# Selective scan: convolution accumulated in PSUM, state updated in one pass, fewer and wider products

**Trace summary.** The page is one execution under the profiler, slowest core; times in us unless marked ns, Lnnn a source line. Parts: engine busy times, 40 slices in busy tenths (PEclk is TensorE's granted clock), DMA queues, the critical chain, the costliest instruction groups (busy, mean ns, idle before and its releaser), DMA issues. The chain is left out here.

```text
span 1451.4 us, 34894 instructions
## 1 busy us (share of the span) xinstructions
PE 1149.2 (79%) x9904; PEld 822.2 (57%) x9905; DVE 1052.6 (73%) x2300; ACT 837.2 (58%) x1983; POOL 631.5 (44%) x718
## 2 busy tenths in 40 slices
PE   4667777857599999363699898989998676999990
PEld 3356666745599999232233333333343655999990
DVE  4499999776566667584988898988990465666665
ACT  4454554553366666352178787877888434666660
POOL 0067877832477777102022222222222224777770
PEclk9689999967799999666599999999999787999995
DMA  4000000016011111376112112121110160111116
GB/s 110 0 1 2 0 0 1 1 44 233 17 51 51 52 51 49 96 229 189 26 24 39 36 26 48 25 48 26 26 25 3 44 233 17 51 51 51 51 49 181
DMA packets 81379, 81.92 MB, mean 56 GB/s; under 512 B 15890, under 2 KB 65682, under 8 KB 81270
## 3 DMA queue, kind: packets, MB, share of 16 engines
q1 hardware_dynamic: 67318, 58.50, 14.6%
q0 software_dynamic: 9728, 19.94, 4.6%
q10 hardware_dynamic: 4224, 2.10, 0.5%
HBM read 51.20 MB, written 29.23 MB: 55 GB/s over the span
## 5 line engine op out<-in xcount | busy, mean ns | idle before, releaser
L2063 DVE TENSOR_REDUCE ag_cand<-ag_pM 128x8 f32<-128x1024 f32 (+2 forms) x288 | 339.2, 1221 | 48.4 <-PE ag_pM L1890 22.6
L2019 ACT ACTIVATE ag_Pt<-ag_pS 128x512 f32<-128x512 f32 x576 | 309.3, 601 | 83.9 <-PE ag_pS L1908 78.0
L1882 PE MATMUL ag_pM<-a_k,a_q 48*128 48x128 bf16 (+3 forms) x1152 | 174.3, 292 | 30.4 <-DMA a_k<-qk_parts 18.2
L1908 PE MATMUL ag_pS<-a_q,a_k 51*128 51x512 bf16 (+3 forms) x768 | 188.5, 337 | 10.2 <-issue 9.2
L1948 PE MATMUL ag_pO<-ag_Pt,a_vg 128*32 128x256 f32 (+2 forms) x2304 | 181.1, 398 | 0.4 <-POOL ag_Pt L1837 0.4
L1837 POOL TENSOR_SCALAR_AFFINE_SELECT ag_Pt<-ag_Pt 128x512 f32<-128x512 f32 (+1 forms) x96 | 75.7, 789 | 230.9 <-ACT ag_Pt L2019 229.6
L710 POOL DMA_INDIRECT f_xg<-h_rows,f_source x152 | 147.3, 969 | 61.1 <-issue 32.3
L1908 PEld LDWEIGHTS ag_pS<-a_q,a_k 51*128 51x128 bf16 x768 | 56.6, 95 | 139.1 <-ACT ag_Pt L2019 112.1
L1882 PEld LDWEIGHTS ag_pM<-a_k,a_q 48*128 48x128 bf16 x1152 | 65.2, 98 | 53.6 <-DVE ag_cand L2063 29.4
L1353 DVE SCALAR_TENSOR_TENSOR f2e_act_r<-f2e_pA,f2e_w,f2e_gl 128x128 f32<-128x128 f32 x228 | 66.0, 345 | 35.9 <-ACT f2e_gl L1313 35.8
L1225 POOL DMA_INDIRECT results<-f1e_yb,f_row x76 | 75.4, 993 | 33.5 <-issue 20.4
(11 more groups left out here) (345 smaller groups left out, 2764.5 us busy)
## 6 DMA issues: line engine op xcount, KB each, us to landing
f_W<-in_We SPq DMA_DIRECT2D x8, 1152.0 KB, 10.4
qk_parts<-aq_part SPq DMA_DIRECT2D x16, 384.0 KB, 2.9
a_q<-qk_parts SPq DMA_DIRECT2D x32, 192.0 KB, 3.7
a_k<-qk_parts SPq DMA_DIRECT2D x32, 192.0 KB, 4.3
f_We<-in_We SPq DMA_DIRECT2D x8, 576.0 KB, 11.2
aq_back<-results SPq DMA_DIRECT2D x16, 256.0 KB, 3.1
qk_parts<-aq_part SPq DMA_DIRECT2D x16, 256.0 KB, 3.5
st_back<-results SPq DMA_DIRECT2D x16, 256.0 KB, 5.7
```

What stands on the lines that cost most here:

```text
L1882: t = nc.tensor.matmul(pM[p][:, r, at * P:(at + count) * P], q[s][rows, j, qt * P:(qt + 1) * P], k[s][rows, j, first * P:(first + count) * ...
L1908: return nc.tensor.matmul(out[:, at * P:at * P + n], k[s][lanes, j, kt * P:(kt + 1) * P], q[s][lanes, j, tiles.start * P:tiles.stop * P], ...
L2019: nc.scalar.activation(Pt[u % UNIT_SLOTS][:, r, :], pS[slot][:], ACT.Exp, scale=SCALE).then_inc(s_taken, 1)
L2063: nc.vector.tensor_reduce(out, src, AX, ALU.max).then_inc(m_taken, 1)
```

**Starting point.**

| | us |
|---|---|
| median of 3 runs | 1464.84 (1452.68 to 1465.88) |
| profiled execution, its own time | 1453.18 |
| its span | 1451.4 |
| busy: PE / DVE / ACT / POOL | 1149.2 / 1052.6 / 837.2 / 631.5 |
| the scan's steps, approximately | 75 to 292 |
| busy from 150 to 180 us: PE / DVE / ACT / POOL | 24.23 / 28.07 / 16.15 / 23.81 |

**Reference program.**

```python
xBC = silu(causal_depthwise_conv(xBC, conv_w, conv_b))   # 512 channels, 4 taps
x, Bm, Cm = xBC[..., :256], xBC[..., 256:384], xBC[..., 384:]
dt = softplus(dt + dt_bias); A = -exp(A_log)
# for each token, 4 heads of 64, state 128:
h = h * exp(dt * A) + (dt * x) * B
y = h @ C
y = y + D * x
y = y * silu(z)
y = y * rsqrt(mean(y * y) + eps) * norm_w
out = y @ W_out.T
```

**Change tried.** The input product goes to two PSUM buffers. ScalarE copies it to pre, which now holds two chunks side by side, so that an even chunk's end is the odd chunk's history; for an odd chunk ScalarE also copies the last three columns to the front for the next chunk. ScalarE then writes the first tap with the bias over pX, and VectorE adds the other three from PSUM to PSUM, the last one into acc. The state is updated by four operations, one for each head, each with a multiply and an add. The segment sums take one product of 512 columns with the mask as weights instead of four with the mask as the moving side. GpSimd's three products of x become one. The transposes of y and the output product share one PSUM buffer and one semaphore, and the copies wait once.

```diff
-        pX = ps("pX", [P, NB, P])
-        pP = ps("pP", [P, 512])
+        pX = [ps(f"pX{i}", [P, NB, P]) for i in range(2)]
...
             def in_proj(item):
-                pe.wait_ge(pre_ready, index(item))
+                pe.wait_ge(conv_tap, less(index(item), 1) * HIST)
...
-                for h in range(SSM_HEADS):
-                    t = nc.tensor.matmul(pD[:, h, :], ma[:, k, h, :], sh.le[:], start=True, stop=True)
-                t.then_inc(decay_psum, 1)
+                nc.tensor.matmul(pD[:], sh.gt[:], ma[:, k, :, :], start=True, stop=True).then_inc(decay_psum, 1)
...
             def back(unit):
                 pe.wait_ge(m_ready, q + 1)
-                pe.wait_ge(xscaled, q * 3 + 1)
+                pe.wait_ge(xscaled, q + 1)
...
             def pre_copy(item):
-                act.wait_ge(hist_ready, j + 1)
-                nc.scalar.copy(pre[:, m, :, HIST:], pX[:]).then_inc(pre_ready, 1)
+                act.wait_ge(conv_tap, less(j, CONV_CHUNKS - 1) * HIST)
+                if odd:
+                    act.wait_ge(hist_clear, 1)
+                    nc.scalar.copy(pre[:, m, :, 0:HIST], pX[m % 2][:, :, P - HIST:])
+                nc.scalar.copy(pre[:, m, :, HIST + odd * P:HIST + (odd + 1) * P], pX[m % 2][:]).then_inc(pre_ready, 1)
+                act.wait_ge(pre_ready, j + 1)
+                nc.scalar.activation(pX[m % 2][:], pX[m % 2][:], ACT.Identity, scale=sh.conv_w[:, m, TAPS - 1:],
+                                     bias=sh.conv_b[:, m:m + 1]).then_inc(first_tap, 1)
...
-                    if k == 0:
+                    if k == 1:
                         dve.wait_ge(pre_ready, j + 1)
+                        dve.wait_ge(first_tap, j + 1)
+                    else:
+                        dve.wait_ge(conv_tap, j * HIST + k - 1)
+                    out = pX[m % 2][:]
+                    if k == HIST:
                         dve.wait_ge(xs_ready, less(j, CONV_CHUNKS - 1))
-                        op = nc.vector.tensor_scalar(acc[:, m, :, :], src, w, sh.conv_b[:, m:m + 1], ALU.mult, ALU.add)
-                    else:
-                        dve.wait_ge(conv_tap, j * TAPS + k)
-                        op = nc.vector.scalar_tensor_tensor(acc[:, m, :, :], src, w, acc[:, m, :, :], ALU.mult, ALU.add)
-                    op.then_inc(conv_tap, 1)
+                        out = acc[:, m, :, :]
+                    nc.vector.scalar_tensor_tensor(out, src, sh.conv_w[:, m, TAPS - 1 - k:TAPS - k], pX[m % 2][:], ALU.mult,
+                                                   ALU.add).then_inc(conv_tap, 1)
...
-            def history(item):
-                nc.vector.tensor_copy(pre[:, m, :, 0:HIST], pre[:, m, :, P:P + HIST]).then_inc(hist_ready, 1)
...
-            def decayed_state(unit):
-                nc.vector.tensor_tensor(Hd[:, k, :, :], H[:, b, :, :], scalars(sh.exp_last, b, n), ALU.mult).then_inc(hd_ready, 1)
...
-                nc.vector.tensor_tensor(H[:, b, :, :], Hd[:, k, :, :], heads(pS[:, 0:D_INNER]), ALU.add).then_inc(h_ready, 1)
+                for h in range(SSM_HEADS):
+                    t = nc.vector.scalar_tensor_tensor(H[:, b, h, :], H[:, b, h, :],
+                                                       kept[:, b, ds(n, 1), h:h + 1].rearrange("p a h -> p (a h)"),
+                                                       heads(pS[:, 0:D_INNER])[:, h, :], ALU.mult, ALU.add)
+                t.then_inc(h_ready, 1)
...
-                for stage, d in ((tap(0), item), (decayed_state, 0), (tap(1), item), (from_state, -BACK), (tap(2), item),
-                                 (next_state, -BACK), (tap(3), item), (output, -BACK), (causal, 0), (history, item),
-                                 (scores, 0)):
+                for stage, d in ((tap(1), item), (from_state, -BACK), (tap(2), item), (next_state, -BACK), (tap(3), item),
+                                 (output, -BACK), (causal, 0), (scores, 0)):
...
-                nc.gpsimd.tensor_tensor(xdt[:, k, :, :], x, scalars(sh.dt, b, n), ALU.mult).then_inc(xscaled, 1)
-                nc.gpsimd.tensor_tensor(xw[:, k, :, :], x, scalars(sh.w_state, b, n), ALU.mult).then_inc(xscaled, 1)
-                nc.gpsimd.tensor_tensor(xD[:, k, :, :], x, spread(sh.Dskip[:], HEADDIM), ALU.mult).then_inc(xscaled, 1)
+                x = heads(xB[:, k, 0:D_INNER]).unsqueeze(1).broadcast_to([P, XS_FORMS, SSM_HEADS, HEADDIM])
+                form = sh.coef[:].rearrange("p (b c) f h -> p b c f h", b=NB)[:, b, ds(n, 1), :, :]
+                nc.gpsimd.tensor_tensor(xf[:, k, :, :, :], x, spread(form.rearrange("p a f h -> p (a f) h"), HEADDIM),
+                                        ALU.mult).then_inc(xscaled, 1)
```

More of the change, by code:

```diff
@@ L30 @@
 HIST = TAPS - 1
+XS_FORMS = 3
 class Shared:
@@ L129, in mamba_inputs @@
         A_neg = sb("A_neg", [P, SSM_HEADS])
+        Dskip = sb("Dskip", [P, SSM_HEADS])
         dtx = sb("dtx", [P, TILES, SSM_HEADS])
@@ L172, in _ @@
                 sp.dma_start(dst[:], args[name]).then_inc(w_in, 16)
-            for dst, name in ((dt_bias, "dt_bias"), (A_neg, "A_log"), (sh.Dskip, "D")):
+            for dst, name in ((dt_bias, "dt_bias"), (A_neg, "A_log"), (Dskip, "D")):
                 sp.dma_start(dst[:], args[name].partition_broadcast(P)).then_inc(w_in, 16)
@@ L200, in _ @@
                     normalise_rows(nc, dve, X, h, s, n, mean, rstd, h_ready)
-            x = dtx[:].rearrange("p t h -> p (t h)")
+            dt, w_state = sh.coef[:, :, 0, :], sh.coef[:, :, 1, :]
             dve.wait_ge(dt_ready, STEPS)
@@ L222, in _ @@
             dve.wait_ge(sp_dve, 8)
-            nc.vector.scalar_tensor_tensor(sh.dt[:].rearrange("p t h -> p (t h)"), x, 0.0, sp_l[:],
+            nc.vector.scalar_tensor_tensor(dt, dtx[:], 0.0, sp_l[:].rearrange("p (t h) -> p t h", h=SSM_HEADS),
                                            ALU.max, ALU.add).then_inc(sp_dve, 1)
@@ L226, in _ @@
             dve.wait_ge(sp_act, 4)
-            nc.vector.scalar_tensor_tensor(sh.a[:], sh.dt[:], -1.0,
+            nc.vector.scalar_tensor_tensor(sh.a[:], dt, -1.0,
                                            A_neg[:].unsqueeze(1).broadcast_to([P, TILES, SSM_HEADS]),
@@ L230, in _ @@
             dve.wait_ge(cum_exp, 3)
-            nc.vector.tensor_tensor(sh.w_state[:], sh.w_state[:], sh.dt[:], ALU.mult).then_inc(sp_dve, 1)
+            nc.vector.tensor_tensor(w_state, w_state, dt, ALU.mult).then_inc(sp_dve, 1)
             nc.vector.tensor_copy(sh.ident_bf[:], sh.ident[:]).then_inc(sp_dve, 1)
-            dve.wait_ge(sp_dve, 12)
+            nc.vector.tensor_copy(sh.coef[:, :, 2, :], Dskip[:].unsqueeze(1).broadcast_to([P, TILES, SSM_HEADS])).then_inc(sp_dve, 1)
+            dve.wait_ge(sp_dve, 13)
         @block.scalar
@@ L258, in _ @@
             nc.scalar.activation(A_neg[:], A_neg[:], ACT.Exp).then_inc(sp_act, 1)
-            for k, dst in enumerate((sh.exp_cum, sh.w_state, sh.exp_last)):
+            for k, dst in enumerate((sh.exp_cum[:], sh.coef[:, :, 1, :], sh.exp_last[:])):
                 act.wait_ge(cum_psum, k + 1)
-                nc.scalar.activation(dst[:].rearrange("p t h -> p (t h)"), pCum[k][:, 0:TILES * SSM_HEADS],
+                nc.scalar.activation(dst, pCum[k][:, 0:TILES * SSM_HEADS].rearrange("p (t h) -> p t h", h=SSM_HEADS),
                                      ACT.Exp).then_inc(cum_exp, 1)
@@ L300, in mamba_scan @@
         NB = BATCH
-        pre = sb("pre", [P, CONV_CHUNKS, NB, HIST + P])
+        pre = sb("pre", [P, CONV_CHUNKS, NB, HIST + 2 * P])
         acc = sb("acc", [P, CONV_CHUNKS, NB, P])
@@ L308, in mamba_scan @@
         M = sb("M", [P, 2, SSM_HEADS, P])
-        xdt = sb("xdt", [P, 2, SSM_HEADS, HEADDIM])
-        xw = sb("xw", [P, 2, SSM_HEADS, HEADDIM])
-        xD = sb("xD", [P, 2, SSM_HEADS, HEADDIM])
+        xf = sb("xf", [P, 2, XS_FORMS, SSM_HEADS, HEADDIM])
+        xdt, xw, xD = xf[:, :, 0], xf[:, :, 1], xf[:, :, 2]
         H = sb("H", [P, NB, SSM_HEADS, HEADDIM])
-        Hd = sb("Hd", [P, 2, SSM_HEADS, HEADDIM])
         y1 = sb("y1", [P, 2, SSM_HEADS, HEADDIM])
@@ L336, in mamba_scan @@
         conv_tap = sem("conv_tap")
-        hist_ready = sem("hist_ready")
+        hist_clear = sem("hist_clear")
+        first_tap = sem("first_tap")
         xs_ready = sem("xs_ready")
@@ L348, in mamba_scan @@
         state_psum = sem("state_psum")
-        hd_ready = sem("hd_ready")
         h_ready = sem("h_ready")
@@ L356, in mamba_scan @@
         ssq_ready = sem("ssq_ready")
-        yT_psum = sem("yT_psum")
+        out_psum = sem("out_psum")
         yT_ready = sem("yT_ready")
-        proj_psum = sem("proj_psum")
         proj_ready = sem("proj_ready")
@@ L407, in in_proj @@
                 n, m, _ = item
-                pe.wait_ge(pre_ready, index(item))
+                pe.wait_ge(conv_tap, less(index(item), 1) * HIST)
                 rhs = hT4[:, :, ds(n, 1), :].rearrange("p b c t -> p b (c t)")
-                nc.tensor.matmul(pX[:], sh.W_inT[:, W_CONV + m * P:W_CONV + (m + 1) * P], rhs,
```

(103 more changed lines are left out.)

3 lines of the change are left out of this document (removed).

**Estimate beforehand.** The prediction took a loop through all engines to replace VectorE as the scan's bound. +5 us for 27 units, +4 for the tail, about 6 saved at first and 4 off the before median gave 1464 us, range 1438 to 1488.

**Outcome.** New time over old: 1.0156, so slower.

| | before | changed |
|---|---|---|
| median, us | 1461.87 (1452.68 to 1465.88, 4 runs) | 1482.53 (1480.99 to 1483.64, 4 runs) |
| ratio, 95% interval | | 1.0156 (1.012 to 1.0193) |
| profiled execution: time / span, us | 1453.18 / 1451.4 | 1483.64 / 1481.9 |

What follows compares the result with a forecast made beforehand.

Steps and rivals of the forecast that it cites:

- VectorE stops being the bound: VectorE in the scan: needs about 4.7 us for a unit instead of 7.2 and no longer paces it.
- A loop through all engines: In the scan, between successive pY products: paces it instead of VectorE, at 6.9 to 7.0 us for a unit.
- the Silu blocks: ScalarE's Silu work in the scan: pushes the loop's unit to some 7.1 us.
- The terms themselves: Loop: tail unit 4.4 to 4.8 us, input product 1.0, first tap 0.65, TensorE's start 2.15 after xB, formerly 1.3.
- 27 units at 0.2 us more: Scan units before the tail: each 0.2 us longer in the new loop, +5 us together.
- The tail's units lose 0.6 us each: Six units at the scan's end, where no convolution runs: each 0.6 us longer, +4 us together.
- The first convolution items save 6 us: The first five convolution items: save about 6 us together.
- Nothing at the scan's end: After the scan's last unit: the prediction listed no cost or saving.
- 4 us off for the median of before: Baseline: before's median lay in the upper half of its own spread, so 4 us was taken off.
- The strongest way to slower: GpSimd's triple product takes 2.0 us or more, holding VectorE's M throughout: +0.55 us in 32 units, 1482 us.

**Why the prediction was wrong.**

The main cause of the loss is GpSimd's one product of 768 elements for x's three forms. VectorE's M (decays times masked scores), on which TensorE waits, runs beside it and ends only 0.55 us after it; this lies in the loop that paces the scan, and the longer wait also brings TensorE's clock down. With the product split into three again the changed kernel took 1455.2 us instead of 1482.5; put alone into the kernel before, the product cost 39.5 us (1497.4 against 1457.9). About 15.6 of the 24.7 us between the changed kernel (1482.53) and the kernel before in a larger set of 25 runs (1457.86) came by way of the clock: filling TensorE's wait with three products that nobody reads brought it to 1467.0 us.

The forecast was 1464 us, no change, and the steps were these.

- *VectorE stops being the bound, 4.7 us of work for a unit.* Right that it stops. Between 150 and 180 us its busy time fell from 28.07 to 21.01 of 30 us. The taps took 747 ns, forecast 0.7. Its busy time was 5.5 us for a unit between 90 and 270 us, of which M's longer hold is 1.0.
- *A loop through all engines takes over, with 6.9 to 7.0 us for a unit and 7.1 with the Silu blocks.* Right for a unit at the full clock: the 13 units without slow products have a mean of 7.06 us. TensorE started 2.25 us after xB, forecast 2.15; ScalarE's first tap took 750 ns, forecast 650; the product 1.47 us, forecast 1.45, and M, held by it, 1.70 us instead of 0.70. The terms themselves (4.4 to 4.8, 1.0, 0.65 and 0.85 us) add up to 6.9 to 7.3 us, and the 26 intervals before had a mean of 7.08 us, not 6.9, so most of the forecast +0.2 us was an error of its base.
- *27 units at 0.2 us more, together +5 us.* This is the step that failed: the loop was priced with TensorE at the full clock throughout. Twelve of the 26 intervals from one M to the next took 7.9 to 9.8 us, and the stretch grew by 21.4 us. In every one of them some of TensorE's products ran at the lower clock; in the longest, pY took 1.97 us instead of 1.11 and the input product 1.92 instead of 1.02. The kernel before had nine units with slow products, but their intervals had a mean of 7.18 us against 7.02 for the others, since VectorE paced them; in the changed kernel there were thirteen, at 8.74 us against 7.06. I had taken the kernel before's indifference to the clock over to a loop that runs through TensorE's products (from pY's start to xB's end, 4.77 us at the full clock and 7.51 in a slow unit). With the wait filled, the 26 intervals took 185.9 us against 184.0 before: +1.9, where +5 was forecast for a steady clock.
- *The tail's units lose 0.6 us each, +4.* Measured +3.1 us: 5.24 us for an interval against 4.4 to 4.8.
- *The first convolution items save 6 us.* They saved 0.8. There the granted clock is 0.53 (60 to 75 us), an input product takes 2.07 us, and the copy and the first tap follow it in turn, so VectorE waited for pX.
- *Nothing at the scan's end.* It cost 5.1 us, from the last M to the norms. With the wait filled 2.3 us of it stayed: 0.8 is M's longer hold, and the remainder was not taken apart.
- *4 us off for the median of before.* Right in sign: it did fall, from 1464.84 to 1461.87 and with 25 runs to 1457.86. It brought the forecast nearer to what the kernel before really takes and left the forecast change at +3 us, where 20.7 to 24.7 were measured.
- *The strongest way to slower: a product of 2.0 us that holds M, 1482 us.* The time came out there by luck, by another way. The product took 1.47 us as forecast; the clock supplied most of the loss.

How far the records support each mechanism: M has two SBUF inputs (decay and GT). Wherever it started beside GpSimd's product, it ended 0.54 to 0.56 us after it, though its own start lay 0.2 to 0.7 us behind the product's. In the kernel before with x's products merged into one, M took 0.68 us in the 27 units where the product had ended or all but ended and 1.66 to 1.68 us in the five where it had not. The taps, with one input in PSUM, kept to 747 ns beside a busy GpSimd. The Trainium skill, GPSIMD Engine Reference, section 8 (Key points), says that GpSimd shares its SBUF interfaces with VectorE and contends with instructions that have two SBUF inputs; the traces agree, with 1702 ns for M beside a product of 1471 ns, 885 beside products of 756, and 696 in the kernel before.

For the clock, the rows show that TensorE waited 1.9 to 2.5 us for M ahead of each of the thirteen slow units, and that it stayed at the upper level in most of the scan once 0.8 us of that wait was filled. The wait alone does not say when the clock falls: the kernel before has waits of 1.9 to 2.3 us with no slow unit behind them, at a granted clock of 0.99 between 210 and 240 us. What decides it was not settled. The Trainium skill, TensorE: Matmul & The Clock Gate, Part 1, states that the throttled state is the default and that activity releases it; the filled wait agrees, with 0.77 and 0.83 raised to 0.97 and 1.00 and 15.6 us given back.

**What to carry to other kernels.**

Before an engine is relieved of work, write down the loop that will pace the kernel in its place, and price it at both of TensorE's clock levels: a bound on VectorE hides a slow TensorE, and a loop through TensorE pays for it (here a slow unit cost 1.7 us, against 0.2 while VectorE was the bound). Merging small GpSimd operations into a wide one saves GpSimd's time (70.0 to 47.1 us here), but delays the first result, and here it held VectorE's M and a copy within SBUF until it ended; keep the form that the next engine waits for in an operation of its own. In each engine's list put what the loop needs ahead of what is needed later: in the changed kernel, moving ScalarE's first tap behind its copy to xB took 32.4 us off (1482.53 to 1450.13), which makes it 0.6% faster than the kernel before (ratio 0.9944, 0.9922 to 0.9967) with the single product still in place.

**What the runs showed that I had not expected.**

- The clock multiplies a change to the loop. Moving ScalarE's first tap behind the copy to xB shortened the undisturbed unit by 0.65 us, 17 us in all, and some 13 us more came from slow units that vanished (13 to 6).
- More work made the kernel faster: 96 products that nobody reads, three in each unit's wait, took 15.6 us off the changed kernel and 20.3 us off the kernel before with x's three products merged into one, and did nothing clear of noise to the kernel before (0.9977, 0.9953 to 1.0001).
- An operation of 12 elements can be the one that pays: VectorE's history copy takes 170 ns at its shortest, 487 in the kernel before on average, and took 1.3 to 1.4 us where it met the long product in the kernel before with x's products merged.
- The attention groups, the same in all eight kernels, took 401.8 to 413.8 us. What sets this was not looked into; it hides most of the 9.5 us by which the scan of the changed kernel with three products ended earlier than that of the kernel before.
